# Moving half of the input projection, the output projection and the weight preparation to other slots of a Mamba and feed-forward kernel

### Which function is being tuned?

```python
xn = _layernorm(x, axis=-1)
x = x + attn_ref(xn, ...) + ffn_ref(xn, ...)

def attn_ref(x, ...):               # selective state space layer, in chunks of 256 tokens
    xr = x @ W_in.T + b_in          # W_in: 4096 x 1024
    xc, res = jnp.split(xr, 2, axis=-1)
    u = silu(causal_depthwise_conv(xc, conv_w, 3) + conv_b)
    dlt, Bm, Cm = jnp.split(u @ W_x.T, [64, 80], axis=-1)
    delta = softplus(dlt @ W_dt.T + b_dt)
    dA  = exp(einsum('bld,dn->bldn', delta, -exp(A_log)))      # 16 states
    dBu = einsum('bld,bln,bld->bldn', delta, Bm, u)
    # in each chunk, from zero: carry = dA * carry + dBu;  y = sum_n carry * C
    return (y * silu(res)) @ W_out.T + b_out                   # W_out: 1024 x 2048

def ffn_ref(x, w_gate, w_up, w_down):      # 4096 x 1024, 4096 x 1024, 1024 x 4096
    # weights ternary: clip(round(w / mean|w|), -1, 1); activations quantized to 8 bits by row
    return bitlinear(silu(bitlinear(x, w_gate)) * bitlinear(x, w_up), w_down)
```

### What was edited?

- The halves of the input projection are apart. The x tiles stay in slots 4 to 34 of the 64 ahead of a chunk's recurrence; the r tiles, one every two slots, go from slots 5 to 35 to slots 36 to 66. A 512 KB load now holds two tiles of one half, and the order of the weights in memory is changed accordingly. The silu of r is taken by four tiles instead of two, in calls of its own.
- The output projection of a chunk goes from slots 15 to 28 after its recurrence to slots 38 to 51.
- The output weights are prepared in slots 0 to 15 instead of -40 to -25, the absolute sums in 16 to 111 instead of -24 to 71, the quantization in 118 to 213 instead of 78 to 173. Odd pieces of the absolute sums are taken by VectorE (reduce_sum), even ones by ScalarE as before. The conversion of the input weights is now eight pieces in slots -76 to -62 and eight in -56 to -28.
- The feed-forward part starts at slot 185 instead of 145. The buffers for silu(r) and for the gated result change from 26 to 20 and from 22 to 28 tiles.

```diff
--- before.py
+++ after.py
@@ -207,12 +207,12 @@
 
     NQ = 16 * NSC
     NSLOT = 64 * NSC
-    FS, FL = 145, 56
+    FS, FL = 185, 56
     K0, K1 = -128, max(NSLOT + 64, FS + FL * NSC + 24)
     STEPS = range(K0, K1)
     LAG = 4
     RDA, RH, RHC, RD, RT = 6, 3, 5, 2, 2
-    RU, RS, RG, RUN, RW = 20, 26, 22, 6, 8
+    RU, RS, RG, RUN, RW = 20, 20, 28, 6, 8
 
     mstk = ExitStack()
     psDB = [mstk.enter_context(nc.psum_tensor("psDB%d" % i, [128, 512], F32)) for i in range(3)]
@@ -279,11 +279,19 @@
 
     def at_wi(k):
 
-        return (k + 76) // 2 if k % 2 == 0 and -76 <= k < -44 else None
+        if k % 2 == 0 and -76 <= k < -60:
+            return (k + 76) // 2
+        return (k + 56) // 4 + 8 if k % 4 == 0 and -56 <= k < -24 else None
 
     def at_r(k):
-        s = k % 64
-        return (nextc(k), (s - 5) // 2) if nextc(k) is not None and s % 2 == 1 and 5 <= s < 37 else None
+
+        c, s = (k - 36) // 64 + 1, (k - 36) % 64
+        return (c, s // 2) if 0 <= c < NSC and s % 2 == 0 and s < 32 else None
+
+    def at_rsilu(k):
+
+        c, s = (k - 43) // 64 + 1, (k - 43) % 64
+        return (c, s // 8) if 0 <= c < NSC and s % 8 == 0 and s < 32 else None
 
     def at_chunk(k, s):
 
@@ -307,7 +315,7 @@
 
     def at_out(k):
 
-        c, s = k // 64 - 1, k % 64 - 15
+        c, s = k // 64 - 1, k % 64 - 38
         return (c, s // 8, s // 4 % 2, s % 4) if 0 <= c < NSC and s % 4 < 2 and 0 <= s < 16 else None
 
     def at_ln(k, d):
@@ -338,7 +346,7 @@
         return (g, r // 8, r // 4 % 2, r % 4) if 0 <= g < NSC and r < 16 else None
 
 
-    P_O, P_A, P_Q = -40, -24, 78
+    P_O, P_A, P_Q = 0, 16, 118
 
     def at_prep(k):
         if P_O <= k < P_O + 16:
@@ -354,7 +362,7 @@
         a = (p - 16) % 96
         return (a // 4 % 2, a // 8, a % 4) if a < 64 else (2, (a - 64) // 4, a % 4)
 
-    K_WS1, K_WS2 = 73, 75
+    K_WS1, K_WS2 = 114, 116
     assert FS + 34 > P_Q + 96 + 2 and P_A + 96 < K_WS1
 
 
@@ -415,12 +423,21 @@
         if at_tr(k) is not None:
             rot = place(("tr", at_tr(k)))
         if at_x(k) is not None:
-            rot = place(("x", at_x(k)))
-            wp_no["x", at_x(k)] = len(wp_free)
-            wp_free.append(None)
+            c, q = at_x(k)
+            rot = place(("x", (c, q)))
+            if q % 2 == 0:
+                wp_no["x", (c, q // 2)] = len(wp_free)
+                wp_free.append(None)
+            else:
+                wp_free[wp_no["x", (c, q // 2)]] = ("tile", tile_no["x", (c, q)] + 1)
         if at_r(k) is not None:
-            rot = place(("r", at_r(k)))
-            wp_free[wp_no["x", at_r(k)]] = ("tile", tile_no["r", at_r(k)] + 1)
+            c, q = at_r(k)
+            rot = place(("r", (c, q)))
+            if q % 2 == 0:
+                wp_no["r", (c, q // 2)] = len(wp_free)
+                wp_free.append(None)
+            else:
+                wp_free[wp_no["r", (c, q // 2)]] = ("tile", tile_no["r", (c, q)] + 1)
         if at_ln(k, 5) is not None:
             rot = place(("lt", (at_ln(k, 5), 0)))
         if at_ln(k, 7) is not None:
@@ -433,8 +450,8 @@
             rot = place(("ws", 1))
         if k == K_WS2:
             rot = place(("ws", 2))
-        if at_sec(k, 35, 8) is not None:
-            rot = place(("gt", at_sec(k, 35, 8)))
+        if at_sec(k, 36, 8) is not None:
+            rot = place(("gt", at_sec(k, 36, 8)))
         if at_gu(k) is not None:
             g, f, col, m = at_gu(k)
             rot = place(("gu", (g, f, col, m)))
@@ -443,7 +460,7 @@
                 wp_free.append(None)
 
 
-    assert all(wp_no["x", (0, q)] == q for q in range(16)) and RW == 8
+    assert all(wp_no["xr"[q // 8], (0, q % 8)] == q for q in range(16)) and RW == 8
     for (kind, key), n in wp_no.items():
         if kind == "gu":
             wp_free[n] = ("tile", tile_no["gu", key + (1,)] + 1)
@@ -483,6 +500,7 @@
     ac_prep = sem("ac_prep")
     ac_gate = sem("ac_gate")
     ve_zero = sem("ve_zero")
+    ve_prep = sem("ve_prep")
     ve_wi = sem("ve_wi")
     ve_bn = sem("ve_bn")
     ve_ag = sem("ve_ag")
@@ -510,6 +528,14 @@
         b, n = tile_at[tile_no[key]]
         return ps_free[b], n + 1
 
+    def prepared(p):
+
+        if p < 16:
+            return ac_prep, p + 1
+        if p < 112:
+            return (ve_prep, (p - 16) // 2 + 1) if p % 2 else (ac_prep, 17 + (p - 16) // 2)
+        return ac_prep, 65 + p - 112
+
     def wfreed(n):
 
         kind, val = wp_free[n]
@@ -518,7 +544,7 @@
     NDIAG = 4 * NSC
     LASTG = NSC - 1
 
-    FFN_FIRST = [g for g in range(NSC) if FS + 41 + FL * g < 64 * (g + 1) + 15 + 6]
+    FFN_FIRST = [g for g in range(NSC) if FS + 41 + FL * g < 64 * (g + 1) + 38 + 6]
     assert FFN_FIRST == []
 
     with nc.Block() as block:
@@ -571,12 +597,16 @@
                     sp.dma_start(s_winT.ap()[:, q * 256:(q + 1) * 256].rearrange("(k part) c -> part k c", k=8),
                                  wring[q % RW][:].rearrange("part (k c) -> part k c", k=8)).then_inc(
                                      wi_out[q % RW], 16)
-                if at_x(k) is not None and at_x(k)[0] >= 1:
+                if at_x(k) is not None and at_x(k)[0] >= 1 and at_x(k)[1] % 2 == 0:
                     c, q = at_x(k)
                     if (c, q) == (1, 0):
                         for b in range(RW):
                             sp.wait_ge(wi_out[b], 16 * 2)
-                    wload(("x", (c, q)), s_winT.ap()[:, q * 256:(q + 1) * 256].rearrange(
+                    wload(("x", (c, q // 2)), s_winT.ap()[:, q * 128:(q + 2) * 128].rearrange(
+                        "(k part) c -> part k c", k=8), 8)
+                if at_r(k) is not None and at_r(k)[0] >= 1 and at_r(k)[1] % 2 == 0:
+                    c, q = at_r(k)
+                    wload(("r", (c, q // 2)), s_winT.ap()[:, DI + q * 128:DI + (q + 2) * 128].rearrange(
                         "(k part) c -> part k c", k=8), 8)
                 if at_gu(k) is not None and at_gu(k)[3] == 0:
                     g, f, col, _ = at_gu(k)
@@ -647,7 +677,7 @@
                 if at_prep(k) is not None:
                     p = at_prep(k)
                     if p >= NWP:
-                        sp.wait_ge(ac_prep, p - NWP + 1)
+                        sp.wait_ge(*prepared(p - NWP))
                     if p < 16:
                         src = w_outT.ap()[p * 128:(p + 1) * 128, :]
                     else:
@@ -657,15 +687,15 @@
                 if at_prep(k - 3) is not None:
                     p = at_prep(k - 3)
                     if p < 16:
-                        sp.wait_ge(ac_prep, p + 1)
+                        sp.wait_ge(*prepared(p))
                         sp.dma_start(s_woutT.ap()[p * 128:(p + 1) * 128, :], wp8[p % 2]).then_inc(wp8_out[p % 2], 16)
                     elif p >= 112:
                         mat, blk, qt = piece(p)
-                        sp.wait_ge(ac_prep, p + 1)
+                        sp.wait_ge(*prepared(p))
                         sp.dma_start(s_w8.ap()[mat, blk, :, qt * 1024:(qt + 1) * 1024],
                                      wp8[p % 2].bitcast(FP8)[:, 0:1024]).then_inc(wp8_out[p % 2], 16)
                     else:
-                        sp.wait_ge(ac_prep, p + 1)
+                        sp.wait_ge(*prepared(p))
                         sp.sem_inc(wp8_out[p % 2], 16)
             for b in range(2):
                 sp.wait_ge(mm_out[b], 16 * 2 * NSC)
@@ -757,17 +787,19 @@
                     c, q = at_x(k)
                     ps = bank(("x", (c, q)))
                     t.wait_ge(ac_lt, 4 * c + 3)
-                    w = weight(("x", (c, q)))
+                    w = weight(("x", (c, q // 2)))
+                    o = q % 2 * 128
                     for k2 in range(8):
-                        mm = t.matmul(ps[:, 0:CH2], w[:, k2 * 256:k2 * 256 + 128],
+                        mm = t.matmul(ps[:, 0:CH2], w[:, k2 * 256 + o:k2 * 256 + o + 128],
                                       xnsc[c % 2][:, k2 * CH2:(k2 + 1) * CH2], start=(k2 == 0), stop=(k2 == 7))
                     mm.then_inc(pe_tile, 1)
                 if at_r(k) is not None:
                     c, q = at_r(k)
                     ps = bank(("r", (c, q)))
-                    w = weight(("x", (c, q)))
+                    w = weight(("r", (c, q // 2)))
+                    o = q % 2 * 128
                     for k2 in range(8):
-                        mm = t.matmul(ps[:, 0:CH], w[:, k2 * 256 + 128:k2 * 256 + 256],
+                        mm = t.matmul(ps[:, 0:CH], w[:, k2 * 256 + o:k2 * 256 + o + 128],
                                       xnsc[c % 2][:, k2 * CH2 + 2:(k2 + 1) * CH2], start=(k2 == 0), stop=(k2 == 7))
                     mm.then_inc(pe_tile, 1)
                 if 0 <= k + 1 < NSLOT:
@@ -807,14 +839,15 @@
                     mm.then_inc(pe_tile, 1)
                 if k == K_WS1:
                     ps = bank(("ws", 1))
-                    t.wait_ge(ac_prep, 112)
+                    t.wait_ge(*prepared(110))
```

(34 more changed lines are left out.)

### Where does the old version spend its time?

One profiled execution on the slowest core, in us unless ns is written; L12 is line 12 of the kernel. 1 busy time (PEld: TensorE's weight loads), 2 busy tenths in 40 slices (PEclk: granted clock), 3 DMA queues, 4 the chain that ended last, 5 costly groups with the idle time before them and its releaser, 6 DMA issues.

```text
span 2616.4 us, 46242 instructions; the slowest of 8 cores (2591.5 to 2616.4 us)
## 1 busy us (share of the span) xinstructions
PE 1834.1 (70%) x11276; PEld 1093.4 (42%) x11276; DVE 1737.8 (66%) x2091; ACT 1844.8 (71%) x3486; POOL 1436.6 (55%) x836
## 2 busy tenths in 40 slices
PE   1231554666545677587878887888798889799888
PEld 1221443343323344354545545554554554454434
DVE  3321677775556456787688767987797769879322
ACT  2256999987877768767686759776987879759211
POOL 0002455866687555764477436854675647867401
PEclk9565786688656898899979998999999999899999
DMA  5977664769566885465436472636544652483584
GB/s 132 277 240 247 188 187 137 224 199 270 149 177 206 247 259 177 132 212 176 152 102 190 149 218 63 210 114 204 169 127 134 206 192 97 135 259 112 163 280 149
DMA packets 331699, 474.93 MB, mean 182 GB/s; under 512 B 19699, under 2 KB 245235, under 8 KB 331381
## 3 DMA queue, kind: packets, MB, share of 16 engines
q1 hardware_dynamic: 331446, 471.97, 59.0%
HBM read 425.69 MB, written 46.20 MB: 180 GB/s over the span
## 4 chain that ended last, share of the span: by engine, by line
PE 27%; ACT 25%; issue 16%; DVE 11%; DMA 10%; POOL 6%; SPq 2%; ACTq 1%; DVEq 1%; POOLq 0%
ACT dAb L864 11%; PE psD L830 8%; DVE hbuf L1021 6%; PE psD L721 6%; PE psY L840 3%; PE psDB L701 3%; PE psD L762 3%; DMA gu<-w_inT 2%; POOL hC L1222 2%; ACT L893 2%; ACT guT L1003 2%; ACT L864 2%; DMA s_w<-guT 2%; PE psD L770 2%; DMA guT<-w_ffn 2%
## 5 line engine op out<-in xcount | busy, mean ns | idle before, releaser
L1222 POOL TENSOR_TENSOR hC<-hbuf,Cbc 128x1024 bf16<-128x1024 bf16 x512 | 1085.9, 2125 | 775.2 <-DVE hbuf L1021 572.4
L1021 DVE TENSOR_TENSOR_SCAN hbuf<-dAb,psDB 128x512 bf16<-128x512 bf16 x1024 | 1193.6, 1205 | 240.2 <-PE psDB L701 187.7
L864 ACT ACTIVATE dAb<-delta_t,alneg 128x255 bf16<-128x255 bf16 x2048 | 855.4, 494 | 2.7 <-ACT crow L943 0.6
L701 PE MATMUL psDB<-diagB,duT 128*128 128x256 bf16 x2048 | 429.2, 303 | 286.9 <-DVE hbuf L1021 245.8
L830 PE MATMUL psD<-wring,xqf 128*128 128x512 fp8e4 x2048 | 506.6, 395 | 72.9 <-DVE delta_t L1061 39.2
L840 PE MATMUL psY<-hC,eye 128*128 128x256 bf16 x2048 | 356.0, 303 | 33.2 <-DVE gated L1145 33.0
L701 PEld LDWEIGHTS psDB<-diagB,duT 128*128 128x128 bf16 x2048 | 198.0, 105 | 400.9 <-issue 355.8
L830 PEld LDWEIGHTS psD<-wring,xqf 128*128 128x128 bf16 x2048 | 198.9, 100 | 302.3 <-issue 121.4
L840 PEld LDWEIGHTS psY<-hC,eye 128*128 128x128 bf16 x2048 | 216.0, 108 | 137.6 <-issue 58.3
L721 PE MATMUL psD<-wring,guT 128*128 128x512 fp8e4 x1024 | 251.4, 393 | 17.0 <-DMA wring<-s_w 8.8
L762 PE MATMUL psD<-xnsc,wring 128*128 128x258 bf16 x1024 | 165.8, 314 | 123.1 <-DVEq L1078 65.5
(11 more groups left out here) (122 smaller groups left out, 1890.1 us busy)
## 6 DMA issues: line engine op xcount, KB each, us to landing
wring<-s_w SPq DMA_DIRECT2D x256, 512.0 KB, 6.4
guT<-w_ffn SPq DMA_DIRECT2D x192, 512.0 KB, 4.5
wring<-s_woutT SPq DMA_DIRECT2D x128, 512.0 KB, 7.0
wring<-s_winT SPq DMA_DIRECT2D x112, 512.0 KB, 6.5
gu<-w_inT SPq DMA_DIRECT2D x16, 1024.0 KB, 9.8
s_w<-guT SPq DMA_DIRECT2D x96, 128.0 KB, 4.7
xt<-xh SPq DMA_DIRECT2D x16, 512.0 KB, 6.8
s_winT<-wring SPq DMA_DIRECT2D x16, 512.0 KB, 11.2
```

The source lines that it names most:

```text
L701: mm = t.matmul(psDB[(2 * n + h) % 3][:].rearrange("p (n t) -> p n t", n=2)[:, :, tb * 128:(tb + 1) * 128], duT[Q // 2 % RT][:, (Q % 2 * 2 ...
L864: s.activation(dAb[n % RDA][:, i * CH + 1:(i + 1) * CH], delta_t[Q // 2 % RD][:, Q % 2 * CH + 1:(Q % 2 + 1) * CH], AF.Exp, bias=0.0, scale ...
L1021: v.tensor_tensor_scan(hbuf[k % RH][:, h * 512:(h + 1) * 512], dAb[k % RDA][:, h * 512:(h + 1) * 512], psDB[(2 * k + h) % 3][:], 0.0, ALU. ...
L1222: g_.tensor_tensor(hC[k % RHC][:], hbuf[k % RH][:], Cbc[u % RUN][:], ALU.mult).then_inc(po_mul, 1)
```

### How fast was the old version?

| | us |
|---|---|
| median of 3 runs | 2620.49 |
| lowest, highest | 2614.68, 2673.71 |
| profiled execution | 2617.98 |
| its span, slowest core (8 cores: 2591.5 to 2616.4) | 2616.4 |
| TensorE busy | 1834.1 (70%) |
| VectorE busy | 1737.8 (66%) |
| ScalarE busy | 1844.8 (71%) |
| GpSimd busy | 1436.6 (55%) |

### What happened to the run time?

The kernel now needs 1.1% less time.

The changed kernel takes 2586.17 us (median of 4 runs, 2582.98 to 2597.55) against 2618.93 us for the kernel before, a ratio of 0.9886 with a 95% interval of 0.9864 to 0.9909: 1.1% faster, where 6% had been forecast, and outside the range given.

What follows compares the result with a forecast made beforehand. It took the transfer queue to bound the kernel ahead of slot 0, then ScalarE, meeting transfers, and alternately TensorE and VectorE: 2620 - 85 - 58 - 63 - 60 + 90 = 2444, taken as 2455 us, range 2385 to 2540.

Steps and rivals of the forecast that it cites:

- slots 106 to 205: Middle of the recurrence: with transfers spread out and no feed-forward up to slot 185, 4.3 us a slot instead of 4.93, 63 us less.
- slots 206 to 511: Rest of the recurrence: half the projection moved into light slots, 3.9 us a slot instead of 4.10, 60 us less.
- Ahead of slot 0: Before the recurrence: output weights and absolute sums leave the transfer queue, slot 0 starts near 160 us, about 85 us less.
- Slots 0 to 105: Start of the recurrence: sums halved on VectorE, quantization and output projection out, 3.7 us a slot instead of 4.25, 58 us less.
- The spread that the prediction had hoped for: Slots 206 to 511: half the projection in light slots evens out TensorE and VectorE, alternately the limit; 60 us less.
- The tail: After the last slot: feed-forward starts 40 slots later, 34 of them with work at 2.64 us each, about 90 us more.

### Why was the prediction wrong?

The direction was right, the size was not: 2455 us with a range up to 2540 were forecast, and 2586 were measured. The main cause of the measured outcome is the preparation's move, less what the output projection's new place costs. The kernel before with the preparation's move alone is 2.3% faster (ratio 0.9769); the projections' move alone does nothing (0.9997); on top of the preparation it takes half of the gain away (0.9886), and putting only the output projection back to its old slots restores it (0.9772).

The steps that failed are two gains in the recurrence: 63 us for slots 106 to 205 and 60 us for slots 206 to 511 were forecast, and these became 4 and 14 us longer. That is 141 of the 148 us by which the sum of the stages fell short. Point by point, with the means of eight cores:

- **Ahead of slot 0, right.** Taking output weights and absolute sums out of that stretch was to save 85 us and saved 70; slot 0 came at 182 us, not at 160. Up to 137 us the chain of waits still runs through the transfers of the input weights, as before; from there to slot 0 it took 45 us, where about 20 had been put.
- **Slots 0 to 105, right in kind.** 58 us were forecast, 42 came. The half of the absolute sums on VectorE is worth 28 of them: with all 96 on ScalarE these slots took 434 us instead of 406. Slots of 3.7 us were not reached: ScalarE is still busy for 376 of 407 us, and VectorE for 354.
- **Slots 106 to 205, the first step that failed.** They were put at 4.3 us because transfers of quantization, feed-forward and projections would no longer meet; 63 us were to be saved, and they took 4 us more. The prediction read the DMA share of 0.66 as the cause. The chain of waits shows a loop of engines instead: scan on VectorE, product with C and then a quantization piece on GpSimd, sign, exponentials and tap on ScalarE, convolution on VectorE, scan. No engine is full in it (ScalarE, the busiest, 396 of 494 us). The wait in its middle, of ScalarE's sign for GpSimd's piece, was there in the kernel before: 75.2 us in the slots with quantization, and 73.2 after. With GpSimd's two operations in the other order, and nothing else changed, that wait fell to 7.4 us, the 100 slots took 448 us instead of 493 and the kernel fell to a ratio of 0.9670, at a higher DMA share. So the order of these two operations is worth 45 of the 67 us that were missing here. The prediction also overlooked what the change itself does here: it leaves 88 of these 100 slots with a quantization piece, where 68 had one. Such a slot took about 1 us more than one behind the quantization (5.2 against 4.1 us before), so 20 more of them come to some 20 us, as an estimate that overlaps with the 45.
- **Slots 206 to 511, the second step that failed.** The prediction took the short slots of a chunk for slots with room, and forecast 60 us of gain from moving projection work there; the stretch became 14 us longer. There was no room: in the short slots (40 to 63 of a chunk) TensorE was busy 91% of the time, and in chunks 4 to 7 the 64 us of its work that they received made them 86 us longer. In the long ones (8 to 31), where the convolution is done, it was busy 82%, and 70 us less work, on the same measure, made them 84 us shorter; the one paid for the other. For the output projection the new place is shown to be the dearer one: in slots 38 to 51, beside the r tiles, 32 us of its TensorE time made slots 40 to 47 of four chunks 42 us longer, and back in slots 15 to 28 45 us of it made slots 16 to 31 36 us longer. Putting it back shortened slots 206 to 511 by 24 us, slots 106 to 205 by 12. Of the 14 us themselves, 10 lie in slots 206 to 255, into which eight pieces of the quantization had come. Even with the output projection back the stretch is only 10 us shorter than before (1231 against 1241), not 60.
- **The r tiles' move is another matter.** With the output projection in its old slots and the r tiles in their new ones, slots 206 to 511 took 1231 us against 1247 with both in their old places (the preparation late in either case). The spread that the prediction had hoped for is worth 16 us there. Slots 106 to 205 took 11 us more, and the whole is even (0.9772 against 0.9769). TensorE is not the sole limit where r went: leaving out half of its products took 40 us from TensorE's busy time and 14 us from the stretch.
- **The tail, right in kind.** 90 us were forecast for starting feed-forward 40 slots later, 67 came; with TensorE busy for 223 of 247 us the tail is its work. So the tail gives back nearly all of the 70 us that were gained ahead of slot 0.

The Trainium skill, page "Perfetto Trace Analysis", section "Optimization Strategy", says that a kernel whose most contended engine changes over time may gain from interleaving those regimes. In these runs the move of the r tiles gained 16 us in slots 206 to 511 but nothing over the whole kernel, and the move of the output projection cost 24 us there.

Left open: why moving r costs 11 us in slots 106 to 205. ScalarE loads its tables 223 times after the change, at 1283 ns each, against 177 times before; with the preparation's move alone it is 191, so that some 30 of the 46 loads came with the projections, whose silu of r is now taken at other slots. Whether this is the reason was not tried. Why the move of both projections is even with the preparation early, and costs with it late, is open too: the output projection was not moved alone in the kernel before. Nor was a kernel tried with the output projection back and GpSimd quantizing first.

### What carries over to other kernels?

A slot that is short is not a slot with room, and idle time of the engine that will do the work is not room either: its busy share told which of two places is the cheaper one for the output projection, but with 83 us of idle time in the long slots, taking 70 us of its work out of them still shortened them by 84. What a place costs is known when a piece of work is moved alone. Where no engine is full and the slots are long all the same, follow the chain of waits once round: if it comes back to the same instruction, the order of two operations on one in-order engine can be worth more (2.2% here) than moving work between slots. And a piece that is moved from the start under the main loop is gained only as far as it does not push another stage out behind the loop: 70 us gained at the start were met by 67 us at the end.

### What did the runs show of the hardware that had not been expected?

TensorE's granted clock can stay between its two levels (1.2 and 2.4 GHz) while the engine is fully busy. TensorE in the kernel after, stretches of 10 us (length, PE busy, granted clock, DMA share, GB/s):

```profile
2190.00:2200.00 10.00, 10.00 (x53) 0.81 0.81 313
2230.00:2240.00 10.00, 10.00 (x57) 0.81 0.34 105
2280.00:2290.00 10.00, 10.00 (x53) 0.81 0.75 254
```

From 2180 to 2380 us nearly all stretches read 0.81, on a TensorE that was busy in most of them without a gap; before the clock fell, from 2150 to 2180 us, TensorE was busy for 30 of 30 us, and from 2160 to 2170 us the granted clock read 1.00 (2.4 GHz). Another core of the same execution, core 4, in two of these stretches:

```profile
2190.00:2200.00 10.00, 8.98 (x55) 1.00 0.44 134
2230.00:2240.00 10.00, 9.88 (x59) 1.00 0.28 93
```

In both of them core 0 reads 0.81 like core 1, and cores 2 to 7 read 1.00. Slots 206 to 511 took 1265 us on core 1 and 1250 to 1260 us on the seven others, so some 200 us at 0.81 are worth, as an estimate, 5 to 10 us; this is why the stages are compared by the means of eight cores. In the profiled execution with all absolute sums on ScalarE, six of the eight cores have such stretches behind slot 105, so the last columns of its row in the table say little. What lowers the clock there the runs do not show.
